# Attention block on one core: columns and values in pairs of steps, the division behind V's tiles, one buffer of normalised heads, the next image's x behind K's placing

## The chip, the cores and the metric

One core of a Trainium2 chip runs the whole program. The metric is device time in microseconds, the median over runs.

## The reference

A transformer block with window attention and relative positions, on 8 images of 32 x 32 tokens of 384 channels, 12 heads of 32:

```python
h = layernorm(x, n1_w, n1_b)
win, pad_hw = window_partition(h, 14)            # 14 x 14 windows; 32 is padded to 42
q, k, v = heads(win @ qkv_w + qkv_b)
attn = einsum('bqc,bkc->bqk', q * scale, k)
attn = softmax(attn + rel_h + rel_w)             # rel_h, rel_w: q times relative-position tables
out = window_unpartition(einsum('bqk,bkc->bqc', attn, v) @ proj_w + proj_b)
x = x + out
return x + gelu(layernorm(x, n2_w, n2_b) @ lin1_w + lin1_b) @ lin2_w + lin2_b
```

## The kernel before

Two stages follow each other. `stage1` does the first norm and the attention and leaves the heads in DRAM (`heads_out`); `stage2` does the projection, the second norm and the MLP. The change lies in `stage1` alone.

`stage1` walks over images `i` and groups `g` of four heads (three per image, 24 in all). A group is two *steps* `n = 2g` and `n = 2g + 1`, of two heads each. Nothing is scheduled by a planner: each engine has its own hand-written order, and semaphores hold them together.

- **TensorE.** `first(i, g)` makes the next group's Q, V and K (`qkv`) and its position products (`positions`), woven with the scores of both steps (`scores`), whose maxima VectorE takes. Then come the first step's six pairs of `columns` (scores again, transposed, with the maximum subtracted; 12 units `u`, two heads for each of six pairs `s`) and `values` (exponentials times V, in f32, each head in its own 64 columns of the array). `second(i, g)` does the same for the second step. In between stand transposes: of the relative positions (`turn_rel`), of V (`turn_v`) and, in the second group of an image, of the next image's normalised x (`turn_x`).
- **PSUM.** `pa` (projections, transposes), `ps` (scores), `pt` (columns) and `po` (values) have two banks each.
- **ScalarE.** `exps` turns a unit's columns into `P`, `values_out` moves values to `AOraw`, `scale_x` applies the norm's weight.
- **VectorE.** `group`: `q_k_lo` (low halves of Q and K), `maxima`, `reciprocals` of the softmax sums of the group before, `normalise` of the next x, `rel_out`, `divide` (heads of the group before, `AOn`, times the spread reciprocals `R`), `v_tiles` (V out of PSUM), `split_h` (high and low part of the next image's h), and in an image's first group `statistics` of the next x, which waits until all of that x has landed.
- **GpSimd (POOL)** issues DMAs in this order: `place_k` for the second step, `place_values` of the last group's second step, `rest_out`, `max_rows`, `rest_in`, `spread` (R), `load_x`, `place_k` for the next group, `place_values` of the first step, and in an image's first group `rstd`, two small operations of its own. `place_values` moves a step's heads into `AOn` and their sums into `Dn`.
- **SyncE (SP)** issues the rest: `place_q`, `place_rel`, the position tables' round trip over DRAM, the sums, and last in a group `store`, which writes `AOn` of the group before to `heads_out`.

Of the kernel before, what the change touches and what calls it, by code (L numbers as in the profile page):

```python
# [17 lines left out]
TOK = H * W  # L18
# [29 lines left out]
LN_USES = [f"L{k}" for k in range(9)]  # L48
LN_AT = (0, 2, 5, 7, 9)

# [77 lines left out]
def stage1(nc, ctx, dram, t):  # L128
# [32 lines left out]
    Mx, M2, KPH, KPL = t["Mx"], t["M2"], t["kbph"], t["kbpl"]  # L161
    Wqkv, RB, ident = t["Wqkv"], t["RB"], t["ident"]

    def next_group(i, g):
# [46 lines left out]
    def _(pe):  # L211
# [79 lines left out]
        def scores(i, n, pairs):  # L291


            N, z = 6 * i + n, n % 2
            for w in pairs:
                if w == 0:
                    pe.wait_ge(s_q[z], 32 * (3 * i + n // 2 + 1))
                    pe.wait_ge(s_k[z], 64 * (3 * i + n // 2 + 1))
                    pe.wait_ge(s_rel[z], 32 * (3 * i + n // 2 + 1))
# [28 lines left out]
        def columns(i, n, u):  # L328
# [6 lines left out]
            if u == 1:  # L335
                pe.wait_ge(s_mf, 3 * i + n // 2 + 1)
            wait(pe, s_exp, 12 * (6 * i + n) + u - 1)
            bank = pt[:, u % 2]
            parts = []
# [21 lines left out]
        def values(i, n, s):  # L361
# [19 lines left out]
            for k, (rows, vals, p0, at, nq) in enumerate(parts):  # L381
                for e in range(2):
                    p = P[:, (2 * s + e) % 4]
                    mm = pe.matmul(bank[64 * e:64 * e + HD + 1, at:at + nq], vals(e), p[0:rows, p0:p0 + nq],  # L384
                                   start=k == 0 and kind != "own", stop=k == len(parts) - 1 and kind != "pad",
                                   skip_group_check=kind != "win")
                    if k == len(parts) - 1:
                        mm.then_inc(s_pv, 1)

        def first(i, g, last, uses):  # L390
# [29 lines left out]
            for s in range(NU // 2):  # L420
                columns(i, n, 2 * s)
                columns(i, n, 2 * s + 1)
                if s > 0:
                    values(i, n, s - 1)
                elif more:
                    qkv_part(ni, ng, n, "k1", uses, 2)
                if s == 0:
                    turn_max(i, n + 1, uses)
                if more and s >= 3:
                    turn_rel(ni, ng, s - 3, n + 1, uses)  # L430

        def second(i, g, last, uses):


            n = 2 * g + 1
            ni, ng = next_group(i, g)
            more = g < G - 1 or not last
            norm = g == 1 and not last
            for s in range(NU // 2):
                columns(i, n, 2 * s)  # L440
                columns(i, n, 2 * s + 1)
                if s == 0:
                    values(i, n - 1, NU // 2 - 1)
                else:
                    values(i, n, s - 1)
                if more and 1 <= s < 3:
                    for k in range(2 * s - 2, min(2 * s, 3)):
                        turn_v(k, n, uses)
                if norm and s >= 2:
                    for k in range(LN_AT[s - 2], LN_AT[s - 1]):  # L450
                        turn_x(i + 1, k, uses)
            values(i, n, NU // 2 - 1)

# [28 lines left out]
    def _(act):  # L482
# [65 lines left out]
        def exps(i, n, u):  # L548
            kind, e, w = UNITS[u]
            N = 12 * (6 * i + n)  # L550
            act.wait_ge(s_st, N + u + 1)
            wait(act, s_pv, N + u - 3)
            p, bank = P[:, u % 4], pt[:, u % 2]
            if kind == "win":
# [54 lines left out]
        def second(i, g, last, uses):  # L609
            n = 2 * g + 1  # L610
            norm = g == 1 and not last
            for u in range(NU):
                exps(i, n, u)
                if u == 1:
                    values_out(i, n - 1, 2)
                if u in (5, 9):
                    values_out(i, n, u // 4 - 1)
                if norm and u >= 5 and u % 2:
                    for k in range(LN_AT[u // 2 - 2], LN_AT[u // 2 - 1]):
                        scale_x(i + 1, k, uses)  # L620
            values_out(i, n, 2)
            pads(6 * i + n + 2)

# [20 lines left out]
    def _(dve):  # L644
# [102 lines left out]
        def divide(i, g):  # L747
            D = 3 * i + g
            dve.wait_ge(s_r, 16 * (D + 1))
            dve.tensor_tensor(AOn[:, D % 2], AOn[:, D % 2], R[:, :], ALU.mult).then_inc(s_mul, 1)  # L750

        def group(i, g, first, last, uses):
# [21 lines left out]
            if more:  # L774
                rel_out(ni, ng, n + 1, uses)
            if g or not first:
                divide(pi, pg)
            if more:
                v_tiles(ni, ng, n + 1, uses)
                if norm:  # L780
                    split_h(i + 1, uses)
            if g == 0 and not last:
# [24 lines left out]
    def _(pool):  # L807
# [20 lines left out]
        def place_values(i, n):  # L828

            g, pp, N = n // 2, n % 2, 6 * i + n  # L830

            waits(pool, (s_pve, 3 * (N + 1)), (s_aos, 16 * (3 * i + g - 1)), (s_rec, 3 * i + g))
            a = AOraw[:]
            pitch = a.ap[0][0]
            half = pp * TOK
            for e in range(2):
                at = 64 * pp + HD * e
                pool.dma_start(AOn[at:at + HD, (3 * i + g) % 2, :], AOraw[64 * e:64 * e + HD, pp, :]).then_inc(s_ao, 16)
            pool.dma_start(Dn[64 * pp:64 * pp + 64, :],
                         bass.AP(tensor=a.tensor, offset=HD * pitch + half, ap=[[64 * pitch, 2], [32, 32], [1, 32]])).then_inc(s_ao, 16)  # L840
# [18 lines left out]
        def group(i, g, first, last, uses):  # L859
# [14 lines left out]
            if g or not first:  # L874
                spread(pi, pg, *([(s_rr, 48 * (3 * ni + ng + 1))] if more else []))
            if g == 0 and not last:
                load_x(i + 1, range(NT) if first else range(6, NT))
            if g == G - 1 and i + 2 < B:
                waits(pool, (s_ht, 9 * (i + 2)))
                load_x(i + 2, range(6))  # L880
            if more:
                k1 = uses(n, "k1")
                place_k(ni, 2 * ng, ((s_pf[k1[0]], k1[1] + 1),))
            place_values(i, n)
# [23 lines left out]
    def _(sp):  # L908
# [35 lines left out]
        def store(i, g):  # L944

            sp.wait_ge(s_mul, 3 * i + g + 1)
            sp.dma_start(ao[i, :, g], AOn[:, (3 * i + g) % 2].rearrange("p (h t) -> p h t", h=2)).then_inc(s_aos, 16)

# [49 lines left out]
def setup(nc, ctx, dram, t):  # L998
# [13 lines left out]
    bv = dram["qkv_b"][2 * DIM:3 * DIM]  # L1012
    fills = [(t["R"][64:128, :], dram["places"]), (t["AOn"][120:123, 0, :], dram["far"]),
             (t["Vp"][:, :, 0:HD], bass.AP(tensor=bv.tensor, offset=bv.offset, ap=[[0, 128], [HD, NH], [1, HD]]))]
# [16 lines left out]
    def _(act):  # L1031
# [10 lines left out]
        for z in range(2):  # L1042
            for e in range(2):
                act.copy(t["Xs"][:, z, e], t["AOn"][:, 0])
                act.copy(t["Ks"][:, 0, z, e], t["R"][:, :])
# [359 lines left out]
def window_attention_block(nc, dram):  # L1405
    with ExitStack() as ctx:
        t = {}
        for name, shape, dt in (
# [10 lines left out]
                ("Mx", [128, 2, 20], F32), ("M2", [20, 128], F32R),  # L1419
                ("P", [128, 4, 2 * CUT], F32), ("AOraw", [128, 2, TOK], F32), ("AOn", [128, 2, TOK], F32),  # L1420
                ("Dn", [128, 32], F32), ("Dr", [128, 32], F32), ("R", [128, TOK], F32)):
# [98 lines left out]
```

## Time and profile before

| | us |
|---|---|
| runs (median; lowest to highest of 3) | 2174.24 (2166.9 to 2185.51) |
| the profiled execution, its own time | 2177.78 |
| its span, first to last instruction | 2175.7 |

Times in the rows are from the start of the span. In a row of the timeline stand the start, the length, the engine, the line, what is written and read, the number of instructions, and in brackets how long the engine was idle before it and what ended that.

### The profile page before, as it was taken

The page shows a single profiled execution, that of the slowest core. Times are in us where ns is not written, and L with a number is a line of the kernel's source. Part 1 is how long each engine was busy: PE and PEld are TensorE (multiplying, and loading weights), DVE is VectorE, ACT ScalarE, POOL GpSimd, SP SyncE. Part 2 cuts the span into 40 slices and gives each one's busy share as a digit, 9 for nine tenths or more (in the row PEclk, how much of TensorE's full clock was granted, in tenths as well). Part 3 has the DMA queues.
Part 4 walks back from the last instruction along what each step waited for, and adds up shares of the span by engine and source line. Part 5 has one row for each costly group of instructions (what it writes and reads, how often), then busy time and mean ns, then how long its engine had stood idle before and what let it go on. Part 6 is the DMA issues. An engine that isn't in the chain of part 4 may idle for free. (4 is left out here: it accounts for less than half of the span.)

```text
span 2175.7 us, 35414 instructions
## 1 busy us (share of the span) xinstructions
PE 2034.6 (94%) x13536; PEld 1721.3 (79%) x13536; DVE 1137.2 (52%) x2326; ACT 748.9 (34%) x1637; POOL 625.8 (29%) x965
## 2 busy tenths in 40 slices
PE   3899999999999999999998389999999999999999
PEld 2677777777777777777776279999999999999998
DVE  5464564654645646556443275555555555555553
ACT  4255444454444545545443221111111111111111
POOL 0444434443334344434342121111111111111110
PEclk9999999999999999999997789999999999999999
DMA  2667767668677676776665331111111111111000
GB/s 77 142 140 163 154 143 143 148 139 156 141 149 159 141 150 143 148 173 150 139 134 118 122 102 44 44 44 36 36 43 43 43 43 43 43 43 34 15 24 29
DMA packets 150987, 216.80 MB, mean 100 GB/s; under 512 B 79543, under 2 KB 110755, under 8 KB 150856
## 3 DMA queue, kind: packets, MB, share of 16 engines
q1 hardware_dynamic: 100728, 132.69, 23.5%
q0 software_dynamic: 50128, 82.34, 19.3%
q8 instruction: 84, 1.38, 0.3%
q14 instruction: 47, 0.39, 0.1%
HBM read 69.64 MB, written 46.79 MB: 54 GB/s over the span
## 5 line engine op out<-in xcount | busy, mean ns | idle before, releaser
L1198 PE MATMUL pY<-W,Hd 128*128 128x384 f32 x2304 | 412.9, 336 | 0.0
L1185 PE MATMUL pH<-h2T,W 128*128 128x512 f32 x1728 | 397.1, 391 | 6.3 <-DVE h2T L1295 6.3
L1198 PEld LDWEIGHTS pY<-W,Hd 128*128 128x128 f32 x2304 | 399.8, 188 | 1.2
L1185 PEld LDWEIGHTS pH<-h2T,W 128*128 128x128 f32 x1728 | 325.5, 189 | 74.1 <-issue 6.7
L238 PE MATMUL pa<-hT,Wqkv 128*128 128x512 f32 x1296 | 364.9, 407 | 2.1 <-DVE hT L679 1.6
L739 DVE TENSOR_REDUCE Mx<-ps 98x2 f32<-98x392 f32 (+2 forms) x576 | 276.2, 521 | 114.6 <-PE ps L307 86.3
L238 PEld LDWEIGHTS pa<-hT,Wqkv 128*128 128x128 f32 x1296 | 224.9, 192 | 39.6 <-issue 5.4
L1237 ACT ACTIVATE GH<-pH,lb 128x512 f32<-128x512 f32 x192 | 132.1, 688 | 354.1 <-PE pH L1185 347.8
L358 PE MATMUL pt<-Xs,Ks 128*98 128x196 f32 (+2 forms) x1920 | 237.9, 267 | 0.0
L555 ACT ACTIVATE P<-pt 98x392 f32<-98x392 f32 x384 | 169.3, 491 | 174.5 <-PE pt L358 172.5
L358 PEld LDWEIGHTS pt<-Xs,Ks 128*98 128x98 f32 (+2 forms) x1920 | 202.3, 170 | 29.8 <-ACT P L555 15.5
L384 PE MATMUL po<-P,V 98*33 98x196 f32 (+2 forms) x1920 | 197.6, 327 | 0.0
L1303 DVE CAST Hd<-GH 128x512 fp32r<-128x512 f32 x192 | 101.9, 531 | 138.2 <-ACT GH L1237 138.2
L1341 POOL TENSOR_TENSOR X<-X,pb 128x384 f32<-128x384 f32 x64 | 80.7, 1291 | 303.2 <-DMA X<-in_x 303.2
L1230 ACT ACTIVATE GH<-pX,n2b,n2w 128x512 f32<-128x512 f32 x48 | 35.7, 776 | 375.1 <-PE pX L1176 372.8
L1305 DVE TENSOR_TENSOR Hd<-GH,Hd 128x512 fp32r<-128x512 f32 x192 | 153.8, 801 | 6.6
L307 PEld LDWEIGHTS ps<-Ks,Xs 127*98 127x98 f32 x768 | 96.7, 168 | 59.1 <-DVE Mx L739 34.3
L307 PE MATMUL ps<-Ks,Xs 127*98 127x196 f32 x768 | 123.7, 269 | 21.0 <-DMA Xs<-RT 14.0
L1163 PE MATMUL pX<-Wp,A 128*128 128x384 f32 x576 | 104.8, 339 | 29.3 <-DVE A L1263 27.8
L384 PEld LDWEIGHTS po<-P,V 98*33 98x33 f32 (+2 forms) x1920 | 92.0, 111 | 45.8 <-issue 1.1
L1163 PEld LDWEIGHTS pX<-Wp,A 128*128 128x128 f32 x576 | 102.0, 191 | 29.9 <-issue 28.0
L850 POOL DMA_DIRECT2D Ks<-K x96 | 53.7, 560 | 247.7 <-PE pt L358 236.5
(129 smaller groups left out, 2427.3 us busy)
## 6 DMA issues: line engine op xcount, KB each, us to landing
Xs<-Q SPq DMA_DIRECT2D x96, 256.0 KB, 7.5
Ks<-K POOLq DMA_DIRECT2D x96, 256.0 KB, 7.3
Xs<-RT SPq DMA_DIRECT2D x96, 224.0 KB
positions_windows<-TS SPq DMA_DIRECT2D x96, 165.4 KB
Ks<-K POOLq DMA_DIRECT2D x96, 128.0 KB, 8.7
AOn<-AOraw POOLq DMA_DIRECT2D x96, 128.0 KB, 8.6
R<-sums POOLq DMA_DIRECT2D x24, 512.0 KB, 9.8
heads_out<-AOn SPq DMA_DIRECT2D x24, 512.0 KB, 10.9
```

The costliest lines, as they stand in the source:

```text
L238: mm = pe.matmul(bank[:, :], Wqkv[:, a, k, col], hT[:, b, k, tok], start=(k == 0 and (a, b) == (0, 0)), stop=(k == KB - 1 and a == 1))
L307: mm = pe.matmul(ps[0:HALF, e, 196 * d:196 * d + 196], Qe[:, AT[2 * w + d]:AT[2 * w + d] + HALF], Ke[:, 196 * w:196 * w + 196], start=True ...
L358: mm = pe.matmul(bank[0:rows, at:at + nq], lhs, Xs[:, z, e, q0:q0 + nq], start=a == 0, stop=a == 1)
L384: mm = pe.matmul(bank[64 * e:64 * e + HD + 1, at:at + nq], vals(e), p[0:rows, p0:p0 + nq], start=k == 0 and kind != "own", stop=k == len(p ...
L555: act.activation(p[0:HALF, 0:392], bank[0:HALF, 0:392], ACT.Exp).then_inc(s_exp, 1)
L739: dve.tensor_reduce(dst, src, AX.X, ALU.max).then_inc(s_red, 1)
L1163: mm = pe.matmul(bank[:, 0:DIM], A[:, a, k, 128 * j:128 * j + 128], Wp[:, b, k, :], start=(k == 0 and (a, b) == (0, 0)), stop=(k == G - 1 ...
L1185: mm = pe.matmul(pH[:, m % 2], W1[:, a, k, 128 * m:128 * m + 128], hT[:, b, k], start=(k == 0 and (a, b) == (0, 0)), stop=(k == KB - 1 and ...
L1198: mm = pe.matmul(pY[:, j, 0:DIM], Hd[:, a, m, 128 * j:128 * j + 128], W2[:, b, m], start=(m == 0 and (a, b) == (0, 0)), stop=(m == FB - 1 ...
L1237: act.activation(GF[:, m % 2, :], pH[:, m % 2], ACT.Gelu, bias=t["lb1"][:, m:m + 1]).then_inc(s_gelu, 1)
L1303: dve.tensor_copy(Hd[:, 0, m], GF[:, m % 2]).then_inc(s_gh, 1)
L1305: dve.tensor_tensor(Hd[:, 1, m], GF[:, m % 2], Hd[:, 0, m].bitcast(F32), ALU.subtract).then_inc(s_gl, 1)
```

## The change

Columns run for two pairs in a row and values after them, in both steps. The odd pairs' columns use the two score banks, `P` has six buffers in place of four, and scores of a new group wait for all exponentials of the last. V's turns and x's turns take other places between the values. On VectorE the division comes after V's tiles. `AOn` has one buffer, so that placing values waits for one store more. On GpSimd the next image's x is loaded after K's placing.

```diff
@@ stage1
+    def columns_bank(u):
+        return (pt if u % 4 < 2 else ps)[:, u % 2]
@@ tensor: scores
+                if w == 0 and z == 0:
+                    wait(pe, s_exp, 12 * N)
@@ tensor: columns
-            wait(pe, s_exp, 12 * (6 * i + n) + u - 1)
-            bank = pt[:, u % 2]
+            if u == 2:
+                pe.wait_ge(s_red, 12 * (6 * i + n + 2 - z))
+            wait(pe, s_exp, 12 * (6 * i + n) + u - 3)
+            bank = columns_bank(u)
@@ tensor: values
-                    p = P[:, (2 * s + e) % 4]
+                    p = P[:, (2 * s + e) % 6]
@@ tensor: first
                 columns(i, n, 2 * s + 1)
-                if s > 0:
-                    values(i, n, s - 1)
-                elif more:
-                    qkv_part(ni, ng, n, "k1", uses, 2)
                 if s == 0:
+                    if more:
+                        qkv_part(ni, ng, n, "k1", uses, 2)
                     turn_max(i, n + 1, uses)
-                if more and s >= 3:
-                    turn_rel(ni, ng, s - 3, n + 1, uses)
+                for v in {1: (0,), 3: (1, 2), 5: (3, 4)}.get(s, ()):
+                    values(i, n, v)
+                    if more and v >= 2:
+                        turn_rel(ni, ng, v - 2, n + 1, uses)
@@ tensor: second (turns(vs, xs): turn_v if more, turn_x if norm)
-                if s == 0:
+                if s == 1:
                     values(i, n - 1, NU // 2 - 1)
-                else:
-                    values(i, n, s - 1)
-                if more and 1 <= s < 3:
-                    for k in range(2 * s - 2, min(2 * s, 3)):
-                        turn_v(k, n, uses)
-                if norm and s >= 2:
-                    for k in range(LN_AT[s - 2], LN_AT[s - 1]):
-                        turn_x(i + 1, k, uses)
-            values(i, n, NU // 2 - 1)
+                    values(i, n, 0)
+                    turns((0,), ())
+                if s == 3:
+                    turns((1,), ())
+                    values(i, n, 1)
+                    turns((2,), (0,))
+                    values(i, n, 2)
+                    turns((), (1,))
+                if s == 4:
+                    turns((), (2,))
+                if s == 5:
+                    turns((), (3,))
+                    for v in (3, 4, 5):
+                        values(i, n, v)
+                        turns((), (v + 1,))
+            turns((), (7, 8))
@@ scalar: exps
-            wait(act, s_pv, N + u - 3)
-            p, bank = P[:, u % 4], pt[:, u % 2]
+            wait(act, s_pv, N + u - 5)
+            p, bank = P[:, u % 6], columns_bank(u)
@@ vector: divide, group
-            dve.tensor_tensor(AOn[:, D % 2], AOn[:, D % 2], R[:, :], ALU.mult).then_inc(s_mul, 1)
+            dve.tensor_tensor(AOn[:, :], AOn[:, :], R[:, :], ALU.mult).then_inc(s_mul, 1)
...
+            if more:
+                v_tiles(ni, ng, n + 1, uses)
             if g or not first:
                 divide(pi, pg)
-            if more:
-                v_tiles(ni, ng, n + 1, uses)
-                if norm:
-                    split_h(i + 1, uses)
+            if norm:
+                split_h(i + 1, uses)
@@ gpsimd: place_values, group
-            waits(pool, (s_pve, 3 * (N + 1)), (s_aos, 16 * (3 * i + g - 1)), (s_rec, 3 * i + g))
+            waits(pool, (s_pve, 3 * (N + 1)), (s_aos, 16 * (3 * i + g)), (s_rec, 3 * i + g))
...
                 spread(pi, pg, *([(s_rr, 48 * (3 * ni + ng + 1))] if more else []))
+            if more:
+                k1 = uses(n, "k1")
+                place_k(ni, 2 * ng, ((s_pf[k1[0]], k1[1] + 1),))
             if g == 0 and not last:
                 load_x(i + 1, range(NT) if first else range(6, NT))
             if g == G - 1 and i + 2 < B:
                 waits(pool, (s_ht, 9 * (i + 2)))
                 load_x(i + 2, range(6))
-            if more:
-                k1 = uses(n, "k1")
-                place_k(ni, 2 * ng, ((s_pf[k1[0]], k1[1] + 1),))
             place_values(i, n)
@@ tiles
-                ("P", [128, 4, 2 * CUT], F32), ("AOraw", [128, 2, TOK], F32), ("AOn", [128, 2, TOK], F32),
+                ("P", [128, 6, 2 * CUT], F32), ("AOraw", [128, 2, TOK], F32), ("AOn", [128, TOK], F32),
...
```

## Rows read from the trace of the kernel before

**Rows 1.** The page's busy time (share of the span) and one of its costliest groups.

```profile
PE 2034.6 (94%) x13536; PEld 1721.3 (79%) x13536; DVE 1137.2 (52%) x2326; ACT 748.9 (34%) x1637; POOL 625.8 (29%) x965
...
L555 ACT ACTIVATE P<-pt 98x392 f32<-98x392 f32 x384 | 169.3, 491 | 174.5 <-PE pt L358 172.5
```

**Rows 2.** Windows by stage: stretch, length, busy time, granted clock, DMA share, GB/s.

```profile
70.00:1235.00 1165.00, 1086.25 (x8604) 850.80 (x8602) 612.13 (x1390) 543.93 (x1344) 442.52 (x776) 0.96 0.68 145
1235.00:2175.70 940.70, 920.40 (x4800) 849.08 (x4800) 487.45 (x853) 177.63 (x247) 168.70 (x160) 0.99 0.13 44
```

**Rows 3.** Timeline of the weight loads (PEld), first step of one group.

```profile
722.96 0.80 PEld L358 LDWEIGHTS pt<-Xs,Ks 128*98 128x98 f32 x8 [0.31 <-ACT P L555]
723.87 0.48 PEld L384 LDWEIGHTS po<-P,V 98*33 98x33 f32 x8
724.65 0.80 PEld L358 LDWEIGHTS pt<-Xs,Ks 128*98 128x98 f32 x8 [0.31 <-ACT P L555]
...
726.35 0.36 PEld L287 LDWEIGHTS pa<-ident,TS 98*112 98x112 f32 x4 [0.31 <-issue]
```

**Rows 4.** Waits of TensorE and its weight loads: total us, times, longest.

```profile
PEld pa L274 <- DVE V L693: 24.8, 10, 3.7
...
PE ps L307 <- DMA Xs<-RT: 14.0, 7, 3.5
```

**Rows 5.** Windows: three second steps, and three stretches of low clock.

```profile
393.90:405.60 11.70, 11.70 (x120) 8.93 (x119) 8.87 (x26) 7.32 (x20) 3.44 (x7) 1.00 0.95 192
535.60:553.00 17.40, 14.34 (x120) 10.67 (x118) 7.78 (x20) 7.50 (x20) 3.40 (x7) 0.80 0.82 169
730.90:746.80 15.90, 15.10 (x150) 11.52 (x150) 10.18 (x26) 11.75 (x29) 5.14 (x11) 1.00 0.85 169
256.60:260.00 3.40, 3.40 (x18) 2.21 (x16) 0.12 (x1) 1.28 (x3) 0.00 (x0) 0.50 0.84 246
543.30:550.10 6.80, 5.73 (x30) 4.31 (x32) 3.19 (x11) 1.93 (x4) 0.00 (x0) 0.50 0.84 218
642.30:649.10 6.80, 6.27 (x34) 4.53 (x34) 1.75 (x8) 2.13 (x4) 0.00 (x0) 0.50 0.89 223
```

**Rows 6.** Timeline, an image's first group into its second (from 697.74).

```profile
677.59 3.53 POOL L857 DMA_DIRECT2D X<-in_x  x6
...
683.73 0.55 POOL L850 DMA_DIRECT2D Ks<-K  x1 [2.61 <-PE pt L358]
...
684.16 0.97 PE L358 MATMUL pt<-Xs,Ks 128*98 128x196 f32 x8
...
686.45 1.00 POOL L838 DMA_DIRECT2D AOn<-AOraw  x2 [0.57 <-ACT AOraw L575]
...
689.74 1.22 DVE L750 TENSOR_TENSOR AOn<-AOn,R 128x1024 f32<-128x1024 f32 x1 [4.45 <-DMA R<-sums]
...
694.91 4.70 DVE L653 BATCH_NORM_STATS2 ST<-X 98x6 f32<-98x384 f32 x10 [2.09 <-DMA X<-in_x]
...
697.74 3.78 PE L238 MATMUL pa<-hT,Wqkv 128*128 128x512 f32 x15
...
702.73 0.60 POOL L850 DMA_DIRECT2D Ks<-K  x1
...
713.52 0.35 DVE L745 RECIPROCAL Dr<-Dn 128x32 f32<-128x32 f32 x1 [3.10 <-DMA Dn<-AOraw]
```

**Rows 7.** Windows: the tops of two second groups.

```profile
697.70:719.70 22.00, 21.34 (x133) 17.35 (x130) 15.24 (x42) 7.17 (x16) 13.81 (x23) 1.00 0.67 153
977.80:999.10 21.30, 21.10 (x132) 17.35 (x131) 14.96 (x41) 7.17 (x16) 13.42 (x23) 1.00 0.68 162
```

**Rows 8.** DMA issues: KB each, median us from issue to landing.

```profile
X<-in_x POOLq DMA_DIRECT2D x14, 84.0 KB, 9.4
...
Dn<-AOraw POOLq DMA_DIRECT2D x48, 8.0 KB, 11.0
```

**Rows 9.** The stores' line (L947): us from issue to landing.

```profile
DMA to landing us min/median/max: 2.8/10.9/14.1
```

More of the change, by code:

```diff
@@ L48 @@
 LN_USES = [f"L{k}" for k in range(9)]
-LN_AT = (0, 2, 5, 7, 9)
 def pa_uses(last):
@@ L438, in second, with turns @@
             norm = g == 1 and not last
+            def turns(vs, xs):
+                if more:
+                    for k in vs:
+                        turn_v(k, n, uses)
+                if norm:
+                    for k in xs:
+                        turn_x(i + 1, k, uses)
             for s in range(NU // 2):
@@ L611, in second @@
             norm = g == 1 and not last
+            scaled = {7: (0, 1), 9: (2,), 11: (3, 4)}
             for u in range(NU):
                 exps(i, n, u)
-                if u == 1:
+                if u == 3:
                     values_out(i, n - 1, 2)
[L616 to L619, printed above, removed]
+                if u == 7:
+                    values_out(i, n, 0)
+                if norm:
+                    for k in scaled.get(u, ()):
                         scale_x(i + 1, k, uses)
+            values_out(i, n, 1)
+            if norm:
+                for k in (5, 6):
+                    scale_x(i + 1, k, uses)
             values_out(i, n, 2)
+            if norm:
+                for k in (7, 8):
+                    scale_x(i + 1, k, uses)
             pads(6 * i + n + 2)
@@ L775, in group @@
                 rel_out(ni, ng, n + 1, uses)
+            if more:
+                v_tiles(ni, ng, n + 1, uses)
             if g or not first:
                 divide(pi, pg)
-            if more:
-                v_tiles(ni, ng, n + 1, uses)
-                if norm:
-                    split_h(i + 1, uses)
+            if norm:
+                split_h(i + 1, uses)
             if g == 0 and not last:
@@ L837, in place_values @@
                 at = 64 * pp + HD * e
-                pool.dma_start(AOn[at:at + HD, (3 * i + g) % 2, :], AOraw[64 * e:64 * e + HD, pp, :]).then_inc(s_ao, 16)
+                pool.dma_start(AOn[at:at + HD, :], AOraw[64 * e:64 * e + HD, pp, :]).then_inc(s_ao, 16)
             pool.dma_start(Dn[64 * pp:64 * pp + 64, :],
@@ L875, in group @@
                 spread(pi, pg, *([(s_rr, 48 * (3 * ni + ng + 1))] if more else []))
+            if more:
+                k1 = uses(n, "k1")
+                place_k(ni, 2 * ng, ((s_pf[k1[0]], k1[1] + 1),))
             if g == 0 and not last:
@@ L946, in store @@
             sp.wait_ge(s_mul, 3 * i + g + 1)
-            sp.dma_start(ao[i, :, g], AOn[:, (3 * i + g) % 2].rearrange("p (h t) -> p h t", h=2)).then_inc(s_aos, 16)
+            sp.dma_start(ao[i, :, g], AOn[:, :].rearrange("p (h t) -> p h t", h=2)).then_inc(s_aos, 16)
         def group(i, g, first, last, uses):
@@ L1012, in setup @@
     bv = dram["qkv_b"][2 * DIM:3 * DIM]
-    fills = [(t["R"][64:128, :], dram["places"]), (t["AOn"][120:123, 0, :], dram["far"]),
+    fills = [(t["R"][64:128, :], dram["places"]), (t["AOn"][120:123, :], dram["far"]),
              (t["Vp"][:, :, 0:HD], bass.AP(tensor=bv.tensor, offset=bv.offset, ap=[[0, 128], [HD, NH], [1, HD]]))]
@@ L1043, in _ @@
             for e in range(2):
-                act.copy(t["Xs"][:, z, e], t["AOn"][:, 0])
+                act.copy(t["Xs"][:, z, e], t["AOn"][:, :])
                 act.copy(t["Ks"][:, 0, z, e], t["R"][:, :])
```

## The prediction

> **What bounds the kernel now.** The page comes first: TensorE is counted busy for 94% of the span [rows 1]. Since the modelled ends of matmuls hide short stalls, I went on to the windows view by stage: the attention stage, from 70 to 1235 us, is the only one that the change touches; the MLP after it takes 940.7 us, to the end of the span at 2175.7, and stays [rows 2]. In the attention stage TensorE's granted clock is 0.96 and the DMA engines are 0.68 busy; in the MLP they are 0.13 busy. So there is a second resource near its limit there.
>
> Then the timeline, for one group (four heads of an image, 24 groups in all). A group has three parts: a *top* (projections of the next group, scores, maxima), the *first* step's columns and values, and the *second* step's. I call the start of the second step's columns S and the start of the next group N. In a group without a stall the second half, S to N, lasts 11.7 us (393.9 to 405.6); the stalled one shown beside it lasts 17.4 [rows 5]. The waits view tells why: weight loads of V's transposes wait 24.8 us, in ten places, for VectorE to copy V's tiles out of PSUM [rows 4]. The timeline shows the cause: in the group whose S is 684.16 the division stands ahead of the V copies in VectorE's order, waits until 689.74 for the spread reciprocals R, and only then do the copies come [rows 6].
>
> **The change, part by part.** My sum is made against the profiled execution's own time, 2177.8 us around a span of 2175.7. The median of the runs shown is 2174.24, 3.5 below it.
>
> *Columns and values in pairs.* Eight column matmuls and eight value matmuls alternate with a period of 724.65 - 722.96 = 1.69 us. The weight loads take 0.80 for the columns and 0.48 for the values, so the loader is idle for 0.41 of it: 0.31 in front of the columns, the other 0.10 in front of the values [rows 3]. What one crossing to the values and back costs lies between 0.41, all of it, and some 0.2, if half of that idle stays in a longer run too. I take 0.31, the one idle that the trace names. Crossings: the first step goes from 5 to 4 (the last group from 5 to 3), a second step from 6 to 4, the last from 6 to 3. Where a second step also turns the next image's x (7 of 24), the chain scale, split, turn sets the end, so that I count nothing there. That makes 25 + 35 = 60 crossings, 60 x 0.31 = 18.6 us less (12 to 25).
>
> *Division behind V's tiles.* The copies no longer wait for R. That removes the 24.8 us [rows 4] and the slow clock that follows the longer of these waits: the stalled half is 17.4 - 11.7 = 5.7 us longer, its wait is between 17.40 - 14.34 = 3.1, TensorE's idle there, and 3.7, the longest of the ten; I take 3.4. The 6.8 us from 543.3 on run at a granted clock of 0.50, the lower level of 1.2 GHz, and the other 2.3 are lost there. Five such stretches follow such waits, 23.8 us together (the first, the fourth and the last shown) [rows 5]: 23.8 x 2.3 / 6.8, about 8 us. Sum 33 less (25 to 33). The division itself, 1.22 us [rows 6], is off TensorE's path. In the groups that split the next image's x it now stands in front of the split. By my count of that chain the last split still ends about when the next projection wants it: nothing is added, and up to 1 us in each of 7 if I am wrong.
>
> *What else goes.* K and Q may be placed once the first step's columns are done. These now end before two values blocks and two turns, at about S - 2.2, where K was issued at 683.73, S - 0.4 [rows 6]. So the transfers start 1.8 us earlier, and the 14.0 us in which scores wait for placed position rows [rows 4] should mostly go, outside the start of the kernel: 5 less (0 to 9). The P buffers (six) and four column banks let ScalarE lag by two steps; its exponentials are 0.49 us each [rows 1], 0.98 a step, against a period of 1.69, so they cost nothing. The new waits of scores for the last exponentials and of the third columns for the last maxima have the projections of 3.8 us (697.74) [rows 6] and a step of columns as cover; without it each would show as a few tenths in 23 groups, some 7 us.
>
> *x behind K's placing, and the top of the second group.* The six loads of x were issued at 677.59, S - 6.6 [rows 6]. Behind K (four issues from S - 2.2, some 0.55 each) they start at S and the last goes out at S + 3.0. The last tile landed at 694.91, S + 10.8, when the statistics began [rows 6]. Now it stands in the same queue behind K. The small copy Dn, that stands there today, takes 11.0 us to land, x's smaller pieces 9.4 [rows 8]. I take 11: S + 14.0 (bounds S + 11.5, if hardly slower than today, and S + 17.4, with the 14.1 us that is the longest landing of a store [rows 9]). N is S + 11.7 - 0.6 = S + 11.1. VectorE is blocked at the statistics until then; queued behind are the next top's Q copy and maxima, on which TensorE's position matmuls wait. From x's landing (694.91) it was 7.8 us to the placing of K for the second step (702.73) and 18.6 to the reciprocals (713.52), since the placing queue holds the variance arithmetic in between [rows 6]. So the reciprocals start at N + 2.9 + 18.6 = N + 21.5. They came at 713.52 - 697.74 = N + 15.8 in a top of 22.0 us, and an unstalled top takes 21.3 [rows 7], so they may come at N + 15.1 for nothing. The stall is 6.4 us. Seven images: 45, and 4 more where the first image loads twelve pieces: 49 (30 to 73). The 0.7 that such tops lose today comes off: 5 less.
>
> *One buffer of normalised heads.* Placing the first step's values now waits until the store of the group before has landed, and on the same queue stand behind it, in order, K for the second step, the other values and the sums, the reciprocals' input. The division can start when V's last copies are done: four column steps, three values blocks, V's turns and two crossings, S + 7.3, so the store is issued at S + 8.5. Stores take 2.8, 10.9, 14.1 us to land (least, median, most) [rows 9]. I take 9, a little under the median, as the 256 KB of placed values are no longer in flight beside it: S + 17.5 = N + 6.4 after a second half of 11.1. Placing values takes 1.0 us for its two pieces [rows 6] and some 0.7 for the sums, K goes out at N + 8.1, the reciprocals 10.8 later (713.52 - 702.73 [rows 6]): N + 18.9, 3.8 more than is free. Seven times, at the third group's end: 25 with some of it overlapped (6 to 45). After the longer second halves of 15.9 us [rows 5] it is hidden; at the end of the first group the statistics hide it.
>
> The Trainium skill ("Trainium Kernel Development and Optimization", Best Practices) tells to double-buffer so that transfers overlap compute, and this edit does the reverse. Today's trace does not show a placing that waits for a store. By that rule alone the whole store would be exposed in each group, 23 x 10.9 = 251 us by the store's row, where the slack in the rows leaves 25.
>
> **Sum.** -18.6 - 33 - 5 - 5 + 49 + 25 = +12: 2177.8 + 12 = 2190 us, 0.7% above the median. The old stall goes, and most of it comes back one part later, as a wait at the next top. About 1% is what a measurement of this kernel can tell from no change; 2152.5 and 2196 are those bounds.
>
> **Rivals.**
>
> *Slower: x lands late.* x is the last in its queue and shares the engines with the store, and a DMA share of 0.82 to 0.95 in these second halves [rows 5] speaks for it; that x is issued only 6.6 us later speaks against. With x at S + 17.4 the reciprocals come at N + 24.9, 9.8 a time: 7 x 9.8 + 4 = 73 in place of 49, 2214 us. It decides from x at S + 14.9 on, where the sum passes 2196.
>
> *Faster: the queues are emptier than I think.* The store lands 6 us after its issue, x at S + 11.5, and K to reciprocals takes 9. Then the second groups lose 2.1 each (15 + 4) and the others nothing: 2177.8 - 61.6 + 19 = 2135, some 2140. For it speaks that 256 KB leave the crowded stretch and that K and Q start earlier; against it, that Q's and the position rows' transfers fill that stretch anyway.
>
> *The pairs do not save.* The 0.31 belongs to each values block, not to the crossing: 18.6 are missing, 2209. That the same 0.31 stands in front of a transpose, where no wait is named [rows 3], speaks against.
>
> *The single buffer decides everywhere:* stores land 14.1 us after the issue, S + 22.6. The three kinds of top then lose about 11, 9 and 4: 7 x 20 + 14 = 154 in place of 74, 2270. That no placing waits for a store today leaves this open. The rule of the Trainium skill on double buffers ("Trainium Kernel Development and Optimization", Best Practices) is the one that speaks for it.
>
> **How the numbers follow.** Forecast 0.46 (its own range 2165 to 2212), x late 0.21, emptier queues 0.20, pairs 0.07, single buffer 0.06. Faster by over 1%: nearly all of the emptier queues, 0.18. Slower by over 1%: x late, single buffer, half of the pairs, and 0.13 of the forecast's upper part: 0.44. The rest, 0.38, is within. The range 2138 to 2228 leaves out the single buffer and the ends of the two large rivals.
>
> **What will show it.** Right: no waits of V's transposes for the copies; second halves near 11.1; fewer idles of 0.31; tops of the second and first groups longer by 6 and 4, with VectorE's statistics ending some 8 us after N and reciprocals waiting for the sums; the placing of values waiting for the store. Wrong: x landing before S + 12 or the store within 6 us of its issue (faster), a granted clock of 0.50 in many tops or waits in every top (slower), or second halves that stay at 11.7.

## The result, and the profile after

The changed kernel takes 2228.18 us (median; 2224.04 to 2231.25) beside 2177.24 for the kernel before (2166.9 to 2194.28): a ratio of 1.0226, 95% interval 1.0196 to 1.0255. It is slower. The forecast was 2190, with 2165 to 2212 as its own range; the time stands outside that one, and at the upper end of the whole range, 2138 to 2228. The profiled execution took 2227.6 us around a span of 2225.8, 50.1 more than the span before.

First the windows by stage, of which [rows 2, 5, 7] are the counterparts. Columns: stretch, length, busy time of PE, PEld, DVE, ACT, POOL, granted clock, DMA share, GB/s.

```profile
72.00:1285.00 1213.00, 1081.47 (x8603) 861.58 (x8603) 613.41 (x1389) 534.57 (x1344) 444.07 (x776) 0.94 0.62 139
1285.00:2225.80 940.80, 921.23 (x4800) 849.80 (x4800) 487.50 (x852) 177.63 (x247) 167.86 (x160) 0.99 0.13 44
...
717.50:728.60 11.10, 11.10 (x120) 8.80 (x119) 4.22 (x12) 6.38 (x18) 3.98 (x7) 1.00 0.96 176
728.60:759.50 30.90, 23.49 (x132) 19.10 (x131) 17.93 (x47) 7.26 (x16) 15.54 (x26) 0.89 0.58 139
...
118.70:160.10 41.40, 25.04 (x133) 20.45 (x132) 18.12 (x47) 7.26 (x16) 13.47 (x23) 0.75 0.54 114
1129.20:1150.50 21.30, 21.10 (x132) 17.36 (x131) 12.76 (x26) 7.17 (x16) 12.89 (x24) 1.00 0.71 153
...
126.40:146.90 20.50, 8.24 (x36) 7.11 (x37) 8.73 (x27) 2.30 (x5) 6.47 (x10) 0.50 0.39 80
737.40:744.20 6.80, 4.20 (x23) 4.20 (x24) 5.14 (x20) 1.04 (x2) 4.73 (x7) 0.50 0.29 47
```

The MLP is as long as before (940.8); all of the loss lies in the attention stage. There the second steps are now 11.1 us (717.5 to 728.6), and none is stalled. The tops are another matter: 30.9 us where an unstalled one takes 21.3, and 41.4 in the first image. The top at 1129.2, in the last image, for which no x is loaded any more, takes 21.3 with the same single buffer.

If TensorE's timeline is cut into parts as in the prediction, the first 22 groups give this (us):

| part | before | after | |
|---|---|---|---|
| first steps (22) | 244.6 | 237.8 | -6.8 |
| second steps (15 without the next image's turns) | 207.5 | 166.9 | -40.6 |
| second steps with turns (7) | 111.2 | 110.2 | -1.0 |
| tops of third groups (7) | 149.1 | 149.1 | 0.0 |
| tops of first groups (7, without the start) | 153.7 | 189.2 | +35.5 |
| tops of second groups (6, without the first image) | 131.6 | 181.1 | +49.5 |
| top of the first image's second group | 21.5 | 41.4 | +19.9 |
| top of the very first group | 27.5 | 24.3 | -3.2 |

These sum to +53.3; the last two groups (steps and tops) give back 6.2, and what lies around the loop adds 3.0: +50.1.

Next the waits of TensorE, VectorE and POOL (total us, times, longest), whose counterparts are [rows 4].

```profile
PEld pa L268 <- DVE Q L741: 47.8, 22, 11.9
...
PE ps L313 <- DMA Xs<-RT: 27.1, 15, 5.0
...
DVE Dr L776 <- DMA Dn<-AOraw: 75.5, 17, 19.4
DVE ST L684 <- DMA X<-in_x: 68.7, 7, 20.0
...
POOL AOn L869 <- issue: 238.7, 19, 16.6
...
POOL VE L841 <- DVE MV L689: 51.8, 8, 23.5
```

V's transposes no longer wait for the V copies: the 24.8 us of [rows 4] are gone. New are position matmuls that wait for VectorE's Q copies (47.8), since VectorE sits at the statistics (68.7); the position rows are waited for longer than before (27.1 for 14.0), and POOL stands 238.7 us in front of placing the heads. The profile can name no releaser there ("issue"); what that wait is for, the store, the next rows show.

The timeline of one image's first group into its second answers to [rows 6]: S is 717.50, N is 728.62 (start, length, engine, instruction, idle before it).

```profile
717.84 3.63 POOL L888 DMA_DIRECT2D X<-in_x  x6
...
724.60 1.21 DVE L781 TENSOR_TENSOR AOn<-AOn,R 128x1024 f32<-128x1024 f32 x1
...
725.84 1.10 SPq L978 DMA_DIRECT2D heads_out<-AOn  x1
...
728.62 3.77 PE L242 MATMUL pa<-hT,Wqkv 128*128 128x512 f32 x15
...
733.80 4.70 DVE L684 BATCH_NORM_STATS2 ST<-X 98x6 f32<-98x384 f32 x10 [8.00 <-DMA X<-in_x]
...
735.35 1.04 POOL L869 DMA_DIRECT2D AOn<-AOraw  x2 [13.88 <-issue]
...
739.39 0.20 POOL L841 TENSOR_TENSOR VE<-MV,eps 128x10 f32<-128x10 f32 x1 [2.31 <-DVE MV L689]
...
741.62 0.60 POOL L881 DMA_DIRECT2D Ks<-K  x1
...
753.25 0.35 DVE L776 RECIPROCAL Dr<-Dn 128x32 f32<-128x32 f32 x1 [3.52 <-DMA Dn<-AOraw]
```

x's last piece lands at S + 16.3, where it was S + 10.8 before; the division starts at S + 7.1 and the store goes out at S + 8.3, each 0.2 from the prediction. The store lands at 734.77 and the heads are placed 0.6 us later: that is POOL's wait. K of the second step is out at N + 13.0, the reciprocals at N + 24.6. All stores together took (least, median, most; [rows 9]):

```profile
DMA to landing us min/median/max: 2.8/6.4/11.7
```

### The profile page after: what moved, and what is told of

Read it like the earlier page. It is cut to its first block and busy times, and to the rows that moved or that the text cites. A ratio compares the mean times of both kernels' runs of the same rounds, so it can differ in the third digit from the quotient of the medians.

```text
span 2225.8 us, 35459 instructions
## 1 busy us (share of the span) xinstructions
PE 2031.6 (91%) x13536; PEld 1733.2 (78%) x13536; DVE 1137.9 (51%) x2326; ACT 739.6 (33%) x1637; POOL 626.5 (28%) x965
## 5 line engine op out<-in xcount | busy, mean ns | idle before, releaser
L242 PE MATMUL pa<-hT,Wqkv 128*128 128x512 f32 x1296 | 371.7, 412 | 5.9 <-DVE hT L710 3.2
L242 PEld LDWEIGHTS pa<-hT,Wqkv 128*128 128x128 f32 x1296 | 229.4, 196 | 43.6 <-DVE hT L710 7.2
L392 PE MATMUL po<-P,V 98*33 98x196 f32 (+2 forms) x1920 | 184.2, 321 | 0.0
L313 PE MATMUL ps<-Ks,Xs 127*98 127x196 f32 x768 | 129.3, 280 | 51.9 <-DMA Xs<-RT 27.1
L313 PEld LDWEIGHTS ps<-Ks,Xs 127*98 127x98 f32 x768 | 101.8, 179 | 94.7 <-issue 48.6
L869 POOL DMA_DIRECT2D AOn<-AOraw x96 | 51.3, 560 | 325.4 <-issue 238.7
L366 PE MATMUL ps<-Xs,Ks 128*98 128x196 f32 (+2 forms) x1152 | 134.6, 260 | 0.0
L578 ACT ACTIVATE P<-pt 98x392 f32<-98x392 f32 x192 | 85.0, 494 | 133.3 <-PE pt L366 133.3
L366 PEld LDWEIGHTS ps<-Xs,Ks 128*98 128x98 f32 (+2 forms) x1152 | 122.6, 171 | 3.3
```

The lines of the kernel that those rows point to most:

```text
L242: mm = pe.matmul(bank[:, :], Wqkv[:, a, k, col], hT[:, b, k, tok], start=(k == 0 and (a, b) == (0, 0)), stop=(k == KB - 1 and a == 1))
L313: mm = pe.matmul(ps[0:HALF, e, 196 * d:196 * d + 196], Qe[:, AT[2 * w + d]:AT[2 * w + d] + HALF], Ke[:, 196 * w:196 * w + 196], start=True ...
L366: mm = pe.matmul(bank[0:rows, at:at + nq], lhs, Xs[:, z, e, q0:q0 + nq], start=a == 0, stop=a == 1)
L578: act.activation(p[0:HALF, 0:392], bank[0:HALF, 0:392], ACT.Exp).then_inc(s_exp, 1)
```

## The experiments

Theory A: x's late rows hold VectorE and POOL, and x's bytes make the store late. Theory B: the single buffer is the cause, wherever x is issued. After the first four runs came theory D: x's bytes among the placings, from S to some ten us behind N, are the late thing, and buffer, position rows and statistics are late only through them.

The table has each kernel's median, its ratio to the kernel before with the 95% interval, and three lengths from the profiled execution (us, means of six): the tops of first and second groups of the second to the seventh image, and, in the third groups just ahead of them, the time from S to the first scores of the next group. Without any stall that time would be 14.7 with pairs (11.1 + 3.6) and 15.3 without, the tops 21.3. The kernels were measured in several rounds, each with the kernel before beside them, whose median moved from 2168.4 to 2178.6 between the rounds; so the ratios compare more closely than the times, and a difference of medians from two rounds is uncertain by some 10 us.

| kernel | us | ratio | S to scores | 1st top | 2nd top |
|---|---|---|---|---|---|
| before | 2177.2 | 1 | 18.5 | 21.6 | 21.9 |
| after | 2228.2 | 1.0226 (1.0196 to 1.0255) | 16.8 | 28.0 | 30.2 |
| e1: after, x ahead of K | 2189.4 | 1.0073 (1.004 to 1.0106) | 17.5 | 27.6 | 25.9 |
| e2: before, x behind K | 2268.4 | 1.0431 (1.0354 to 1.0508) | 20.0 | 28.3 | 32.5 |
| e3: before, one buffer | 2199.2 | 1.0099 (1.0068 to 1.0131) | 18.5 | 23.5 | 24.6 |
| e4: before, V first | 2180.1 | 0.9991 (0.9955 to 1.0027) | 17.6 | 24.5 | 26.4 |
| e5: after, x early | 2172.3 | 1.0011 (0.9984 to 1.0038) | 15.2 | 25.5 | 27.1 |
| e6: after, two buffers | 2230.8 | 1.0273 (1.0227 to 1.0319) | 18.4 | 26.1 | 30.9 |
| e7: before with pairs | 2192.5 | 1.0115 (1.0086 to 1.0144) | 18.6 | 23.9 | 23.4 |
| e8: before, x early | 2194.7 | 1.011 (1.0067 to 1.0152) | 18.2 | 21.4 | 21.7 |
| e9: e5 and e6 together | 2158.0 | 0.9919 (0.9881 to 0.9958) | 16.5 | 23.6 | 25.7 |
| e10: e4 and e8 together | 2158.5 | 0.9928 (0.9896 to 0.9959) | 16.3 | 23.5 | 21.7 |
| e11: after, no x | 2143.7 | 0.9857 (0.9789 to 0.9925) | 14.8 | 23.1 | 24.7 |
| e12: e9, rstd late | 2138.2 | 0.9862 (0.9827 to 0.9897) | 15.8 | 23.0 | 22.5 |

**e1, x back ahead of K's placing.**

```diff
+            if g == 0 and not last:
+                load_x(i + 1, range(NT) if first else range(6, NT))
+            if g == G - 1 and i + 2 < B:
+                waits(pool, (s_ht, 9 * (i + 2)))
+                load_x(i + 2, range(6))
             if more:
                 k1 = uses(n, "k1")
                 place_k(ni, 2 * ng, ((s_pf[k1[0]], k1[1] + 1),))
-            if g == 0 and not last:
...
```

> The changed kernel with x's loads put back ahead of K's placing; pairs, V's tiles ahead of the division and one buffer of normalised heads stay. Theory A (x's late rows hold VectorE and POOL, and their bytes make the store late that the single buffer waits for): most of the 105 us that the tops have gained goes, 2150 to 2175 us, and the tops of first and second groups fall from 27 and 30 us to 22 to 25 us. Theory B (the single buffer is the cause wherever x is issued): only the statistics' share goes, 2200 us or more, tops still 26 us or more.

Neither theory's number: 2189, between them. The first image's second top falls from 41.4 to 21.3, the other second tops from 30.2 to 25.9; VectorE's wait for x falls from 68.7 to 4.8. The first groups' tops hardly move. So x's place in the queue costs some 33 us by the ratios, 39 by the medians (2228.2 - 2189.4); what is left is not the statistics. Part of it is the first K (K for the next group's first step), which stands behind x again: in the third groups it lands at S + 16.0 to 19.6 and the position rows at S + 13.7 to 15.6, where in the changed kernel K landed at S + 10.7 to 12.1 and the rows at S + 15.5 to 17.7. The scores now wait for K:

```profile
PE ps L313 <- DMA Ks<-K: 12.9, 3, 4.9
```

POOL still waits 265.4 us in front of placing the heads, too. How what is left divides between K and the single buffer no run separates.

**e2, x behind K in the kernel before** (the same move in `before`, nothing else).

> The kernel before with only x's loads moved behind K's placing; two buffers, division ahead of V's tiles. Theory A: the second groups' tops rise by 7 to 9 us (statistics, rstd, K's second placing one after the other), 2215 to 2245 us. Theory B: no more than 1% from the kernel before, 2170 to 2195 us. The V waits (32 us in all before) shrink or stay, since R's spread no longer stands behind x's bytes: to be read from the second steps' lengths.

2268, beyond what either theory gave, on A's side. The waits are these:

```profile
PE ps L307 <- DMA Xs<-RT: 62.2, 18, 5.8
...
DVE ST L653 <- DMA X<-in_x: 97.1, 7, 21.1
...
POOL VE L810 <- DVE MV L658: 144.0, 8, 22.9
```

The second steps are 11.7 us, so the V waits have gone although the division still stands ahead of V's tiles: R, no longer beside x's bytes, lands at S + 3.1 at the latest, where it landed up to S + 7.1. x's last piece lands at S + 17.5 to S + 20.5 (first image apart). The tops take that back and far more. This one edit alone does more harm than the whole change.

**e3, the single buffer in the kernel before** (`AOn` of one buffer, `place_values` waiting for the last store).

> The kernel before with only the buffer of normalised heads made single; x ahead of K's placing, division ahead of V's tiles. Theory A: the store lands early enough, tops of first and second groups up by 0 to 3 us, 2175 to 2205 us. Theory B: tops up by 5 to 7 us in 14 groups, 2245 to 2270 us.

2199, as A expected: the tops rise by 1.9 and 2.6 us, though POOL waits 278.8 us in front of the heads. The single buffer costs something by itself too, 1%, but far from all.

**e4, V's tiles ahead of the division in the kernel before.**

```diff
+            if more:
+                v_tiles(ni, ng, n + 1, uses)
             if g or not first:
                 divide(pi, pg)
-            if more:
-                v_tiles(ni, ng, n + 1, uses)
...
```

> The kernel before with only V's tiles put ahead of the division. If the V waits are on the path with all of their length: 32 us less, 2140 to 2150 us, second steps all 11.7 us and tops as before. If the later division and store are given back at the tops: 2165 us or more.

The V waits go (second steps 11.7 us, 31.6 us less over 22 groups) and the time stays: 0.9991. The waits that stand in their place:

```profile
PE ps L307 <- DMA Xs<-RT: 18.1, 11, 3.5
PE ps L307 <- DMA Ks<-K: 12.3, 4, 5.1
...
POOL VE L810 <- DVE MV L658: 96.2, 8, 16.6
```

From a third group's S the next scores come at 17.6 us, 1.0 earlier than before, although the second step is 3.2 shorter: what they need lands no sooner. The position rows land at S + 14.5 to 16.4 (before 14.7 to 15.8), and the first K, which stands behind x in POOL's queue, at S + 14.7 to 20.5 (before 15.3 to 18.7); K is the last of the two in all six of these groups. In the kernel before, the stalled second step had covered both landings. In the second groups the statistics, the rstd behind them and K behind that now lie more of their length after N: 4.4 us a top. A wait of TensorE for a late transfer was taken away, and the next transfer in line was just as late.

**e5, x's loads ahead of R's spread, in the first step.**

```diff
+            if g == 0 and not last:
+                load_x(i + 1, range(NT) if first else range(6, NT))
+            if g == G - 1 and i + 2 < B:
+                waits(pool, (s_ht, 9 * (i + 2)))
+                load_x(i + 2, range(6))
             if g or not first:
                 spread(pi, pg, *([(s_rr, 48 * (3 * ni + ng + 1))] if more else []))
...
```

> The changed kernel with x's loads issued before the spread of the sums, in the first step, where the transfer engines stand half idle, and not behind K's placing; the single buffer, the pairs and V's tiles first stay. Theory D (x's bytes among the placings, from the second step's columns to ten us into the next group, are the late thing; the single buffer, the position rows and the statistics are late only through them): all tops near 21.3 us, the 113 us over that length gone, 2110 to 2135 us. Theory B (the single buffer holds K's second placing also without x's bytes): tops still 24 us or more in the first and second groups, 2165 us or more.

2172, 56 us less than the changed kernel, but not the 2110 to 2135 of theory D. The position rows are in time (2.2 us of waits for 27.1) and x lands ahead of S (S + 2.2 in the first image); still POOL waits 199.2 us in front of the heads. R's issue now stands behind x's, R lands as late as S + 11.1, the division and the store move with it, and the single buffer passes that on. That is not all: in four second groups R landed before the division wanted it, and their tops took 23.4 us once and 27.0 to 27.5 three times, with the heads placed at N + 2.0 to 2.9, once the store had landed, and rstd and K's second placing behind them (K at N + 5.9 to 6.9).

**e6, two buffers of normalised heads, x behind K** (and, to make room, exps of five buffers: that costs 0.2 us in each second step with turns, nothing in the others). Parts of the changed lines:

```diff
-AOn[:, :], AOn[:, :], R
+AOn[:, D % 2], AOn[:, D % 2], R
-(s_aos, 16 * (3 * i + g))
+(s_aos, 16 * (3 * i + g - 1))
-("P", [128, 6, 2 * CUT], F32)
+("P", [128, 5, 2 * CUT], F32)
```

> The changed kernel with two buffers of normalised heads and, to make room, five buffers of exps for six; x stays behind K's placing. Theory B: 2125 to 2150 us, tops near 21.3 us. Theory D: the position rows still land 16 to 18 us behind the second step's first columns and the statistics still hold POOL; first groups' tops 23 to 26 us, second groups' 26 to 30 us, 2180 to 2215 us.

2231: no gain, so B falls where x is behind K; and above what D expected. POOL's wait in front of the heads is gone, but others have grown:

```profile
PE ps L313 <- DMA Xs<-RT: 53.5, 16, 6.6
...
POOL VE L841 <- DVE MV L689: 139.2, 8, 24.8
...
POOL AOn L869 <- issue: 2.8, 1, 2.8
```

In a second step that loads x the heads now go out at S + 3.9, among K, the position rows and x, and the scores wait 53.5 us for the position rows instead of 27.1. With x behind K the buffer decides only which transfer is late. By the rule of the Trainium skill that double buffers let transfers overlap compute ("Trainium Kernel Development and Optimization", Best Practices) the second buffer should have paid. It does where x is issued ahead of K or earlier (the kernel before beside e3: 22 us; e9 beside e5: 14 us), and not here.

**e7, the pairs alone** (the changed kernel with x ahead of K, two buffers, division ahead of V's tiles, five exps buffers).

> The changed kernel with all but the pairs undone: two buffers, x ahead of K's placing, division ahead of V's tiles (five buffers of exps, to make room). If the pairs' 18.6 us arrive: 2158 to 2163 us. Theory D: first and second steps are shorter, but where x is loaded the next group's scores start no sooner than the position rows land, so a part is given back, 2163 to 2175 us.

2192, slower than before by 1.15%. The steps are shorter as predicted (first steps 10.80 for 11.12), and the V waits are as before (24.9 us), but the first and second tops take 2.4 and 1.5 us more, as in e4. The scores come no sooner after S than in the kernel before (18.6 and 18.5 us). In the third groups the first K lands at S + 16.3 to 20.3, behind x, and the position rows, on which theory D had set, at S + 13.8 to 15.5. Why the sum is even above the kernel before, and not only equal to it, was not taken further apart.

**e8, x early in the kernel before.**

> The kernel before with x's loads issued before the spread of the sums and nothing else. Theory D: the V waits (32 us over 21 groups) and the longer tops (16 us) go together, 2125 to 2145 us. If the V waits come from R's own bytes, and not from x's: second steps as before, 2160 us or more.

2195, slower by 1.1%, where 2125 to 2145 was expected: the V waits stay.

```profile
PEld pa L274 <- DVE V L693: 33.9, 13, 5.2
```

They came from R's own landing, and R's issue now stands behind x's. So each half is worth nothing alone: V first alone 0.9991, x early alone 1.011.

**e9, x early and two buffers in the changed kernel.**

> The changed kernel with x's loads issued before the spread of the sums and two buffers of normalised heads (five buffers of exps): pairs and V's tiles first stay. With x early, the first and second groups' tops were still 25.5 and 27.1 us, POOL waiting for the store before it could place the finished heads. If that wait is what is left: tops 21.3 to 22.5 us, 2115 to 2140 us, faster than both kernels. If transfers are still late without it: tops 24 us or more, 2160 us or more.

2158, faster than both kernels, by 0.8% over the one before, but 18 us above the 2140 that were expected at most. The second tops are at 25.7 us: x is there, but the statistics stand behind the division, which waits for R, and POOL waits 85.0 us at rstd with K's second placing behind it. The six second groups show it one by one: where R lands at S + 9.7 to 10.3 (four) the tops take 27.1 to 28.2, where it lands at S + 6.6 and 7.5 they take 22.0 and 21.4.

**e10, V first and x early in the kernel before.**

> The kernel before with V's tiles ahead of the division and x's loads ahead of the spread of the sums; no pairs, two buffers. Second steps 11.7 us (15.9 where the next image is normalised). If the position rows land in time without x's bytes: tops near 21.5 us, 2130 to 2150 us, and the pairs' 18.6 us are the distance to the run with pairs. If the V wait only moves: tops of 24 to 26 us, 2170 us or more.

2158: together they gain 0.7%, 36 us less than x early alone (2194.7 - 2158.5). The second tops stay at 21.7: with the longer steps of this kernel N is later, and x, early, does not hold the statistics. The time is between the two that were expected (2130 to 2150; 2170 or more), and e9, which is this kernel with pairs and five exps buffers, takes the same 2158: the pairs' 18.6 us are not there.

**e11, the changed kernel without x's loads.**

```diff
-            wait(dve, s_x, 16 * LOADS * i)
...
-            if g == 0 and not last:
-                load_x(i + 1, range(NT) if first else range(6, NT))
-            if g == G - 1 and i + 2 < B:
-                waits(pool, (s_ht, 9 * (i + 2)))
-                load_x(i + 2, range(6))
```

> The changed kernel without x's loads in the loop and without the statistics' wait for them: it goes on with the first image's rows, so its output is not the reference's; the single buffer, the pairs and V's tiles first stay. Theory D (the single buffer costs only where x's bytes make the store late): all tops 21.3 to 21.6 us, 2110 to 2125 us. Theory B: tops of 23 us or more, 2150 us or more.

2144, between D and B: 84 us of the changed kernel's time hang on x's transfers. The tops do not all fall to 21.3; two tops of second groups in the windows view:

```profile
675.70:700.80 25.10, 22.72 (x134) 18.67 (x132) 15.24 (x42) 7.17 (x16) 15.63 (x26) 0.93 0.65 147
390.30:417.90 27.60, 23.57 (x133) 19.39 (x132) 15.34 (x41) 7.17 (x16) 16.31 (x27) 0.88 0.61 137
```

Of the 117 us by which the tops of the 22 groups exceed 21.3 each, 39 remain: K's second placing still stands behind the heads, which wait for the store, and in second groups behind rstd. Theory D holds for most of the loss, not for all.

**e12, e9 with rstd moved into the second group's top.**

```diff
                 rest_out(ni, ng, uses(n, "T4"))
+            if g == 1 and not last:
+                rstd(i + 1)
...
             place_values(i, n)
-            if g == 0 and not last:
-                rstd(i + 1)
```

> The kernel with x's loads early and two buffers, with POOL's rstd of the next image moved from the end of the first group to the second group's top, behind the store of the rest's rows. If rstd's wait for the statistics (11.8 us on POOL, K's second placing behind it) is what keeps the second groups' tops at 25.6 us: they fall to 21.3 to 22.5 us, 20 to 25 us less, 2130 to 2140 us. If late landings of Dn hold them without it: 24 us or more, 2150 us or more.

2138, 1.4% faster than the kernel before and some 4% than the changed one, as expected. The second tops fall from 25.7 to 22.5 us; POOL's wait at rstd:

```profile
POOL VE L841 <- DVE MV L689: 13.0, 1, 13.0
```

That single wait is the one of the kernel's start (at 28 us); the seven in the loop are gone.

## Why the prediction missed by 38 us

*The pairs* (-18.6) and *V's tiles first* (-33) came out where they were looked for: 51.6 predicted, 54.6 measured (6.8 + 40.6 + 1.0 + 6.2, the last two groups with their tops). A crossing costs its 0.31: a first step is 0.31 shorter, a second 0.60. But e4 and e7 show that neither term reaches the end of the kernel by itself: both make N earlier, and what N needs next, the first K and the position rows, is set by transfers: with x ahead of K, K is late (e1, e4, e7), with x behind K the rows are. The prediction's own question, what is late next, was put to the single buffer and to x, not to these two. Nor do the edits add up one by one: alone they change the time by +4.3% (x behind K, e2), +1.0% (one buffer, e3), -0.1% (V first, e4) and +1.2% (pairs, e7), 6.4% in sum, and together by 2.3%.

*The waits for position rows* (-5) had the wrong sign. Q and K do start earlier, at S - 2.2 and S - 1.7, but N is earlier too, and x, issued from S + 0.4 to S + 4.0, now goes out at the same time as the rows: 27.1 us in place of 14.0. Of the 27.1 us, 25 stand in the tops of first and second groups (11.4 and 13.6). Of the 14.0, 2.5 had fallen in the start and 10.6 in the last three groups, where no x is loaded.

*x behind K* is the term that was mis-sized. x was to land at S + 14.0; it lands at S + 15.3 to 17.7 in six images and at S + 27.2 in the first, where twelve pieces are loaded. The rival "x lands late" (from S + 14.9 on, at S + 17.4: 2214 us) is the case that happened. The chain behind x (statistics, rstd, K, sums, reciprocals) was right in its order. Forecast for these tops: 49 less the 5 that they lose already; measured 69.4 more than before (49.5 + 19.9). The first image alone has 20 of them, for the 10 that the sum had (6.4 + 4). A second chain ends close behind this one: rstd also stands behind the heads' placing, which now waits for the store. In the changed kernel POOL still waits 2.2 to 2.7 us for the statistics after that placing, so that the statistics hide the store there, as the prediction said. But e1, where x is in time, takes only 45.6 of the 69.4 us back. The other 24 stay: there POOL comes to rstd late from the store and the heads, and in the second to the seventh image no longer waits for the statistics.

*The single buffer* was to cost 25 in the first groups; these tops rose by 35.5, with 11.4 us of waits for position rows in them. The store was sized well: out at S + 8.34, landing at S + 16.1 to 20.0 where x is in flight (predicted S + 17.5). The reciprocals come at N + 19.2 to 22.7 where N + 18.9 was predicted, since K and the sums, issued then, land later. That the buffer costs nothing behind the long second steps was right (third tops 21.3). The 251 us of a store exposed in every group did not come: the single buffer alone costs 22 us (e3).

*The clock* was not in the terms of the tops. 14 stretches in the 22 groups ran at a granted clock of 0.50, the lower level of 1.2 GHz, 88.5 us together for 23.8 before (the first top left out); they lie in the long tops, after TensorE had waited.

The forecast sum of the tops was +64 (49 + 25 - 5 - 5), the measured one +101.7: that difference of 38 is the miss. Of the other rivals, "the queues are emptier" fell with the store, which took 7.8 to 11.7 us where x was in flight; "the pairs do not save" with the shorter steps; "the single buffer decides everywhere" with the third tops, which gained nothing.

## What to carry to other kernels

Where a stretch of placings fills the transfer engines, a wait that ends on one of them is worth no more than the distance to the next landing: before costing its removal at full length, take the landing that TensorE needs next and see whether it moves too. A load that nobody needs for half a group belongs in the stretch where the engines are idle, but then every queue and every value issued behind it has to be looked at, here R's spread and rstd. Edits that gain nothing one by one (0.9991, 1.011) can gain together.

## What was not expected

- With x's six loads next to K's first placing, either that K or the position rows are late: in the third groups K landed at S + 16.0 to 19.6 with x ahead of it (e1) and at S + 10.7 to 12.1 with x behind it, the rows at S + 13.7 to 15.6 and at S + 15.5 to 17.7. The transfer engines are at a share of 0.96 in that stretch (717.5 to 728.6).
- The same 512 KB store landed 2.8 to 5.1 us after its issue without x's loads in flight and 7.8 to 11.7 us with them, in the same program (the changed kernel). x is not the only load that does this: in e3, where the store goes out earlier (S + 4.7 to 6.5), closer behind the placings of Q and K, it took 7.6 to 9.2 us in second groups, where no x is loaded.
- Loading x earlier, in a half idle stretch (the first steps, where the engines' share was 0.56 to 0.62 in five groups of the kernel before), made the kernel before slower by 1.1% (0.7 to 1.5%), with V waits of 33.9 us in place of 24.8; the rest of that loss was not traced.
